# Second attention: row sums from a column of ones, normalised once per four query tiles

### What does this kernel compute?

```python
QKV = x @ qkv.T
Q, K, V = jnp.split(QKV, 3, axis=-1)
q, k, v = (a.reshape(B, S, 16, 8) for a in (Q, K, V))
q, k = _apply_rope(q, cos, sin), _apply_rope(k, cos, sin)
...
scores = jnp.einsum('bhsd,bhtd->bhst', q, k) / math.sqrt(8.0)
scores = scores * mask
scores = jnp.where(scores == 0.0, -jnp.inf, scores)
attn = jax.nn.softmax(scores, axis=-1)
out = jnp.einsum('bhst,bhtd->bhsd', attn, v).transpose(0, 2, 1, 3).reshape(B, S, D)
return out @ wo.T
...
x = x + _layernorm(_L1_attn_ref(_layernorm(x), L1_attn_qkv, L1_attn_wo))
```

### What was edited?

V1 gets a ninth column of ones for each head, so that the product with the values gives the row sums in one more row of pO for each head. The accumulator of the exponential, the reciprocals, the spread and the transpose per group go; VectorE copies pO to attn1T as it is. Once per chunk of four query tiles (16 items) there are two more rounds of transposes: in "D" TensorE picks the sums out of attn1T with a matrix of four columns, and VectorE takes 16 reciprocals for each partition; GpSimd spreads them over 4 x 128 columns; in "F" TensorE transposes them, and ScalarE copies them to SBUF; then GpSimd multiplies the chunk of attn1T in place. D comes 22 and F 26 items after the first of its chunk, but for the last chunk. Some buffers move (V1, Zb, parts1), and two waits follow from that.

```diff
+CHUNK = 4
+SUMS_AT, FACTORS_AT = 22, 26
...
+    c[:, C_SUMS:C_SUMS + HPG] = i[:, None] == np.arange(HPG) * (P // HPG) + DH1
...
+                for q in range(self.chunks):
+                    if step == min(CHUNK * heads * q + SUMS_AT, self.n + QUEUED + 1):
+                        self.add(step, "D", q, ["dve"])
+                    if step == min(CHUNK * heads * q + FACTORS_AT, self.n + QUEUED + 2):
+                        self.add(step, "F", q, ["act"])
...
+        spread1 = [wo0s[:, CHUNK * s:CHUNK * (s + 1), :] for s in range(2)]
+        factor1 = [w1s[:, :, :].rearrange("p s f -> p (s f)"), w2s[:, :, :, :].rearrange("p s c d -> p (s c d)")]
...
-                sp.wait_ge(A[1]["n"], (half + 1) * ST)
+                sp.wait_ge(normed, (half + 1) * (ST // CHUNK))
...
+            def normalise(q):
+                plan = L[1]
+                c, b, first = plan.chunk(q)
+                pool.wait_ge(A[1]["cp_dve"], q + 1)
+                if q >= 2:
+                    pool.wait_ge(A[1]["t"], plan.side("F", q - 2) + 1)
+                pool.tensor_copy(
+                    spread1[q % 2].rearrange("p t (h w) -> p t h w", h=HPG),
+                    rden[:, q % 2, :].rearrange("p (t h o) -> p t h o", t=CHUNK, o=1).to_broadcast([P, CHUNK, HPG, P // HPG]))\
+                    .then_inc(sums_spread, 1)
+                values = attn1T[:, b, c, first * P:(first + CHUNK) * P]
+                pool.wait_ge(A[1]["cp_act"], plan.side_copied("F", q))
+                pool.wait_ge(A[1]["n"], CHUNK * (q + 1))
+                pool.tensor_tensor(values, values, factor1[q % 2], ALU.mult).then_inc(normed, 1)
...
                 if what == 4:
-                    return nc.scalar.copy(V1[:, j * TPB:(j + 1) * TPB, :], p)
+                    return nc.scalar.copy(V1[:, j * TPB:(j + 1) * TPB, :, 0:DH1],
+                                          p.rearrange("p (t h d) -> p t h d", t=TPB, h=HEADS))
...
-            def factors_out(a, g):
-                act.wait_ge(a["o"], g + 1)
-                nc.scalar.copy(rs[:, g % 2, :], pO[:, P:2 * P]).then_inc(a["rs"], 1)
...
+                        if what == "F":
+                            if args >= 2:
+                                act.wait_ge(normed, args - 1)
+                            nc.scalar.copy(factor1[args % 2], pT[r % TBANKS][:, :]).then_inc(a["cp_act"], 1)
+                            continue
...
-                            total = den[:, g % 4, h:h + 1]
-                            if g >= 4 and h == 0:
-                                act.wait_ge(a["rd1"], g - 3)
+                            total = None
...
-                        dve.wait_ge(a["rs"], g + 1)
-                        nc.vector.tensor_tensor(put(*plan.order[g]), pO[:, 0:P], rs[:, g % 2, :], ALU.mult).then_inc(a["n"], 1)
+                    dve.wait_ge(a["o"], g + 1)
+                    nc.vector.tensor_copy(put(*plan.order[g]), pO[:, 0:P]).then_inc(a["n"], 1)
...
-                def reciprocals(g):
-                    dve.wait_ge(a["p"], (g + 1) * plan.heads)
-                    nc.vector.reciprocal(rden[:, g % 2, 0:plan.heads], den[:, g % 4, 0:plan.heads]).then_inc(a["rd1"], 1)
-                def spread(g):
-                    dve.wait_ge(a["rd1"], g + 1)
-                    if g >= 2:
-                        dve.wait_ge(a["o"], g - 1)
-                    nc.vector.tensor_copy(
-                        rdb[:, g % 2, :].rearrange("p (h w) -> p h w", h=plan.heads),
-                        ...
...
+                        if what == "D":
+                            dve.wait_ge(a["t"], r + 1)
+                            if args >= 2:
+                                dve.wait_ge(sums_spread, args - 1)
+                            nc.vector.reciprocal(rden[:, args % 2, :], pT[r % TBANKS][:, 0:CHUNK * HPG]).then_inc(a["cp_dve"], 1)
+                            continue
...
-                if k == 1:
-                    pe.wait_ge(a["rd"], g + 1)
-                    nc.tensor.transpose(pO[:, P:2 * P], rdb[:, g % 2, :], ident)
...
-                            v, rows = V1[:, b * ST + kt, head * DH1:(head + 1) * DH1], slice(h * w, h * w + DH1)
+                            v, rows = V1[:, b * ST + kt, head, :], slice(h * w, h * w + DH1 + 1)
...
+                            elif what == "D":
+                                c, b, first = plan.chunk(args)
+                                pe.wait_ge(a["n"], CHUNK * (args + 1))
+                                for t in range(CHUNK):
+                                    m = nc.tensor.matmul(pT[r % TBANKS][:, t * HPG:(t + 1) * HPG],
+                                                         attn1T[:, b, c, (first + t) * P:(first + t + 1) * P], sums, start=True, stop=True)
+                            elif what == "F":
+                                pe.wait_ge(sums_spread, args + 1)
+                                for t in range(CHUNK):
+                                    m = nc.tensor.transpose(pT[r % TBANKS][:, t * P:(t + 1) * P], spread1[args % 2][:, t, :], ident)
```

More of the change, by code:

```diff
@@ L61 @@
 REGION = 160
-C_IDENT, C_CAUSAL, C_UPPER, C_IOTA, C_END = 0, 128, 256, 384, 392
+C_IDENT, C_CAUSAL, C_UPPER, C_IOTA, C_SUMS, C_END = 0, 128, 256, 384, 392, 396
 def constant_table():
@@ L115, in __init__ @@
         self.at_step = [[] for _ in range(self.n + 8)]
+        self.chunks = 0 if project else len(self.order) // CHUNK
         self.copied = {"act": 0, "dve": 0}
@@ L151, in side, with chunk @@
         return next(r for r, (w, a, _) in enumerate(self.rounds) if (w, a) == (what, args))
+    def chunk(self, q):
+        c, b, _ = self.order[CHUNK * q]
+        first = min(qt for _, _, qt in self.order[CHUNK * q:CHUNK * (q + 1)])
+        return c, b, first
     def side_copied(self, what, args):
@@ L235, in build @@
         attn1T = at(0, "attn1T", [P, B, G1, S])
[L236 to L239, removed]
+        V1 = at(40, "V1", [P, NT, HEADS, DH1 + 1])
+        Zb = [at(kib, f"Zb{n}", [P, S], BF16) for n, kib in enumerate((32, 34, 49))]
+        Sm = at(52, "Sm", [P, NMASK, S])
+        parts1 = at(152, "parts1", [P, PARTS, S], BF16)
         QS = at(64, "QS", [P, B, HPG, S], BF16)
@@ L248, in build @@
         xn2 = at(152, "xn2", [P, ST, D])
-        rdb = at(128, "rdb", [P, 2, P])
-        rs = at(129, "rs", [P, 2, P])
         wo1s = at(130, "wo1s", [P, D])
@@ L272, in build @@
         ident = cst[:, C_IDENT:C_IDENT + P]
+        sums = cst[:, C_SUMS:C_SUMS + HPG]
         den0 = sb("den0", [P, 2, HPC, ST])
@@ L275, in build @@
         factorsT = sb("factorsT", [HPC * ST, P])
-        den = sb("den", [P, 4, HPG])
-        rden = sb("rden", [P, 2, HPG])
+        rden = sb("rden", [P, 2, CHUNK * HPG])
         nmax = sb("nmax", [P, 4])
@@ L340, in build @@
         split_step, wide_ready, ld_wo1 = sem("split_step"), sem("wide_ready"), sem("ld_wo1")
-        names = ["s", "mx", "z", "p", "t", "cp_act", "cp_dve", "rd1", "rd", "o", "rs", "n"]
+        names = ["s", "mx", "z", "p", "t", "cp_act", "cp_dve", "o", "n"]
         A = [{n: sem(f"a{k}_{n}") for n in names} for k in range(2)]
@@ L344, in build @@
         pO_cleared = sem("pO_cleared")
+        sums_spread, normed = sem("sums_spread"), sem("normed")
+        ones_ready = sem("ones_ready")
         rope_cos, rope_sin, rope_done, part_a, part_v, part_stored = sem("rope_cos"), sem("rope_sin"), sem("rope_done"), sem("part_a"), sem("part_v"), sem("part_stored")
@@ L643, in _ @@
                     power_of(2, 1, j)
+                if b == 0:
+                    pool.memset(V1[:, :, :, DH1:DH1 + 1], 1.0).then_inc(ones_ready, 1)
+                else:
+                    normalise(0)
                 pool.wait_ge(ld_rot, 32)
@@ L650, in _ @@
                     pool.tensor_tensor(rotated(i, 1), rotated(i, 1), sin[:, :], ALU.mult).then_inc(rope_sin, 1)
+            for q in range(1, L[1].chunks):
+                normalise(q)
             powers(3)
@@ L689, in part @@
                 if j == 0:
-                    act.wait_ge(rope_done, i + 1)
+                    act.wait_ge(rope_done, i + 1 if i < 2 else 4)
                 else:
@@ L744, in exponential @@
                                              accum_out=total).then_inc(a["p"], 1)
-                for i in range(plan.n + QUEUED + 1):
-                    if k == 1 and plan.ends_group(i - QUEUED):
-                        factors_out(a, plan.group(i - QUEUED))
+                for i in range(plan.n + QUEUED + 3):
                     if k == 0:
@@ L936, in outputs @@
                 def outputs(g):
[L938 to L943, removed]
-                        dve.wait_ge(a["rs"], g + 1)
-                        nc.vector.tensor_tensor(put(*plan.order[g]), pO[:, 0:P], rs[:, g % 2, :], ALU.mult).then_inc(a["n"], 1)
+                    dve.wait_ge(a["o"], g + 1)
+                    if k == 0 and g % ST == 0 and g > 0:
+                        copy_turned(g // ST - 1)
```

(31 more changed lines are left out.)

### What did one profiled run look like?

The page is one execution under the profiler, slowest core; times in us unless marked ns, Lnnn a source line. Parts: engine busy times, 40 slices in busy tenths (PEclk is TensorE's granted clock), DMA queues, the critical chain, the costliest instruction groups (busy, mean ns, idle before and its releaser), DMA issues.

```text
span 1218.3 us, 27937 instructions
## 1 busy us (share of the span) xinstructions
PE 1101.8 (90%) x10106; PEld 835.3 (69%) x10106; DVE 862.1 (71%) x2486; ACT 814.3 (67%) x1915; POOL 349.4 (29%) x345
## 2 busy tenths in 40 slices
PE   5999999999999999999899995988888888888866
PEld 3787878888878788889577663665556556556645
DVE  6655656565656565656423647999999999999964
ACT  3666676667666666750234443998889989989943
POOL 1884645546464545504000302010000000000033
PEclk8999999999999999999699996997999999999989
DMA  6222222222232232200111044022310202100001
GB/s 164 60 70 65 75 62 60 58 77 67 60 75 72 71 77 71 70 20 21 40 35 36 27 142 62 1 41 88 66 30 17 45 2 45 31 16 6 2 5 35
DMA packets 35322, 62.87 MB, mean 52 GB/s; under 512 B 4811, under 2 KB 18147, under 8 KB 35187
## 3 DMA queue, kind: packets, MB, share of 16 engines
q1 hardware_dynamic: 35186, 61.09, 20.7%
HBM read 27.39 MB, written 7.47 MB: 29 GB/s over the span
## 4 chain that ended last, share of the span: by engine, by line
PE 57%; DVE 18%; issue 11%; ACT 6%; POOL 5%; DMA 2%; SPq 1%; ACTq 0%; POOLq 0%; DVEq 0%
PE pT L1295 12%; PE pO L1218 12%; PE pS L1256 10%; DVE Zb L973 9%; PE pS L1362 5%; PE pT L1166 3%; ACT probs L742 3%; DVE Sm L988 3%; PE pT L1375 3%; PE pS L1330 2%; PE pT L1170 2%; ACT PT L722 1%; PE pS L1461 1%; DVE stats L833 1%; POOL Kl L609 1%
## 5 line engine op out<-in xcount | busy, mean ns | idle before, releaser
L1295 PE MATMUL pT<-cst,probs 128*128 128x128 f32 x2304 | 367.1, 286 | 53.7 <-ACT probs L742 50.5
L1295 PEld LDWEIGHTS pT<-cst,probs 128*128 128x128 f32 x2304 | 255.9, 142 | 148.5 <-ACT probs L742 100.1
L742 ACT ACTIVATE probs<-probs,nmax 128x128 f32<-128x128 f32 (+7 forms) x256 | 198.7, 776 | 130.5 <-DVE nmax L983 129.6
L722 ACT COPY PT<-pT 128x512 f32<-128x512 f32 (+3 forms) x576 | 263.8, 481 | 15.5 <-PE pT L1295 14.5
L983 DVE CUSTOM_DVE_ANT_0 probs<-pS,causal_wide 128x128 f32<-128x128 f32 (+7 forms) x256 | 192.2, 751 | 91.4 <-PE pS L1256 83.8
L1218 PE MATMUL pO<-PT,V 128*64 128x128 f32 (+1 forms) x4608 | 233.4, 281 | 1.9 <-DVE attnT L942 1.1
L742 ACT ACTIVATE probs<-Sm,nmax 128x128 f32<-128x128 f32 (+7 forms) x256 | 199.5, 779 | 51.3 <-DVE nmax L988 46.4
L1218 PEld LDWEIGHTS pO<-PT,V 128*64 128x64 f32 (+1 forms) x4608 | 181.2, 114 | 35.5 <-issue 20.1
L973 DVE TENSOR_SCALAR Zb<-pS 128x128 bf16<-128x128 f32 (+7 forms) x256 | 192.7, 753 | 12.8 <-PE pS L1262 12.4
L988 DVE CUSTOM_DVE_ANT_0 Sm<-pS,Zb 128x128 f32<-128x128 f32 (+7 forms) x256 | 193.4, 755 | 4.5
L566 POOL TENSOR_TENSOR rstd<-rstd,power 128x4 f32<-128x4 f32 x32 | 32.6, 1019 | 533.3 <-DVE rstd L840 533.3
(11 more groups left out here) (189 smaller groups left out, 1337.9 us busy)
## 6 DMA issues: line engine op xcount, KB each, us to landing
wq_t<-factors SPq DMA_DIRECT2D x32, 256.0 KB, 4.0
Qs<-Ql SPq DMA_DIRECT2D x30, 256.0 KB, 3.8
Kh<-Kh SPq DMA_DIRECT2D x30, 256.0 KB, 3.6
Kl<-Kl SPq DMA_DIRECT2D x30, 256.0 KB, 4.6
split_q<-parts SPq DMA_DIRECT2D x18, 256.0 KB, 3.5
KS<-split_k SPq DMA_DIRECT2D x24, 192.0 KB
QS<-split_q SPq DMA_DIRECT2D x8, 512.0 KB
w1s<-in_w SPq DMA_DIRECT2D x16, 128.0 KB, 2.3
```

Source lines behind the costliest of these rows:

```text
L722: nc.scalar.copy(PT[:, g % 2, h, k0 * P:(k0 + nk) * P], pT[r % TBANKS][:, 0:nk * P])\
L742: nc.scalar.activation(probs[:, i % NPROB, 0:n], src[:, 0:n], ACT.Exp, bias=nmax[:, i % 4:i % 4 + 1], scale=-1.0, accum_out=total).then_in ...
L1295: m = nc.tensor.transpose(pT[r % TBANKS][:, kt * P:(kt + 1) * P], probs[:, item % NPROB, (k0 + kt) * P:(k0 + kt + 1) * P], ident)
```

### How fast was the old version?

| | |
|---|---|
| time, median of 3 runs | 1220.84 us (1219.69 to 1224.03) |
| span of the profiled execution | 1218.3 us |
| busy: PE, DVE, ACT, POOL | 1101.8, 862.1, 814.3, 349.4 us |
| ACT exponentials, second attention, 760 to 1130 us | x220, 177.2 us, mean 805 ns |
| ACT reads of their accumulator, same stretch | x220, 42.0 us, mean 191 ns |
| ACT copies of the transposed exponentials, same stretch | x340, 151.5 us, mean 482 ns |
| ACT copies pO to rs, same stretch | x55, 13.8 us, mean 250 ns |
| PE transposes of rdb, same stretch | x55, 15.7 us, mean 285 ns |
| DVE multiplications pO by rs, same stretch | x56, 15.7 us, mean 281 ns |
| DVE copies of pO in the first attention | x122, 34.2 us, mean 281 ns |

### Did it help?

The kernel now needs 1.1% more time.

The changed kernel takes 1234.89 us (median of four runs, 1231.4 to 1240.69) where the kernel before takes 1220.26 on the same chip: slower, ratio 1.0114, interval 1.0076 to 1.0152. The profiled execution is the fastest of the four.

A forecast was written before the change was run, and what follows sets the result against it. VectorE was taken to set the pace in the second attention, busy 48.07 of 50 us. The terms -9 - 4 + 2 + 3 + 2 summed to -6 us, giving 1215 us, range 1206 to 1224.

The forecast's parts named there:

- 9 by the spread copies: Second attention, VectorE: only the spread copy shows in the period, 0.14 us each; 64 removed gain 9 us.
- 4 by a relieved ScalarE: Second attention, short tiles: ScalarE loses accumulator reads and factor copies; 4 of about 12 us VectorE idle time return.
- 7 us added: Second attention and its end: reciprocals 2 us, VectorE waits with clumped TensorE work 3, serial chain 2.
- waits of VectorE for the sums and TensorE's clumped extra work, 3 us: Second attention: VectorE waits for sums computed after TensorE's transposes, plus TensorE's extra work on short tiles; 3 us added.
- 16 reciprocals included: Second attention, VectorE: 16 added reciprocals at about 0.14 us each, 2 us added.
- The end: Ahead of the output projection: a serial chain of sums, reciprocal, spread and transposes adds 2 us.
- the later gather hides: Output projection, second half: its later gather costs nothing, as its matmuls start at 1166.37, its statistics at 1169.98.
- The rival that was named: Second attention: VectorE waits 1 us per sum, as long for scores; 1244 us worst, 1228 half hidden; slower: chance 0.15.

### Why was the prediction wrong?

**What was forecast.** 1215 us, faster by half a per cent: 13 us taken away (9 by the spread copies, 4 by a relieved ScalarE), 7 us added. Measured were 1234.9.

**The main cause** is the work that the change adds: for each chunk of four query tiles a round of matmuls on TensorE that picks the sums and one that transposes the factors, with a reciprocal, a spread and a multiplication between and behind them. With all of it left out the kernel took 1209.3 us, where the kernel before took 1221.5 in the same comparison. So the change takes away 12.3 us and puts 25.6 in.

**What the removal brings: right.** Three small VectorE operations of 167, 227 and 281 ns went or were exchanged in each group, but on long tiles only 0.13 us of each group's time went with them. The reciprocal had run in the gap in which the second pass waits for the mask, and the output copy takes as long as the multiplication did. Durations would have promised 25 us (0.167 + 0.227, 64 times); starts of the same operation, one period apart, gave 9, and the kernel without rounds showed 12.3. In a chunk of long tiles the removal gave 0.5 us, which is four spread copies; in chunks of short tiles it gave 0.7 and 1.1, and the surplus there fits the relief of ScalarE, which no run took apart. The Trainium skill, page "VectorE: DVE Perf Modes", section "Rules for kernel authors", advises to minimise the number of operations because each is followed by a drain. Here the number alone was no measure: an operation that filled a dependent gap cost 0.00 us of a 2.40 us period.

**The step that failed: the term "waits of VectorE for the sums and TensorE's clumped extra work, 3 us".** By the medians it measured about 22 us (25.6 less the 3.6 of the last chunk, 16 reciprocals included, which were put at 2 more). In the profiled executions the rounds make the stretch from the first mask of the stage to the last 17.9 us longer (406.7 to 424.6 us); the rest of the 22 is not placed, but that execution is 3.5 us faster than the median of the changed kernel's runs. The rounds cost most where tiles are short. There VectorE needs 0.80 us for an item of 256 keys, and a sums round holds TensorE 0.95 us. The next scores stand behind the round on TensorE, and VectorE behind the scores. The timeline of the changed kernel in a chunk of short tiles:

```profile
867.20 0.42 DVE L990 TENSOR_SCALAR Zb<-pS 128x256 bf16<-128x256 f32 x1
...
867.41 0.95 PE L1313 MATMUL pT<-cst,attn1T 128*128 128x4 f32 x8
...
868.34 0.22 PE L1277 MATMUL pS<-causalb,identb 128*128 128x128 bf16 x1
868.40 0.26 DVE L1036 RECIPROCAL rden<-pT 128x16 f32<-128x16 f32 x1 [0.32 <-PE pT L1313]
868.59 0.42 DVE L990 TENSOR_SCALAR Zb<-pS 128x256 bf16<-128x256 f32 x1
...
872.12 0.55 DVE L990 TENSOR_SCALAR Zb<-pS 128x384 bf16<-128x384 f32 x1
872.59 1.06 PE L1318 MATMUL pT<-cst,wo0s 128*128 128x128 f32 x4
...
874.12 0.56 DVE L990 TENSOR_SCALAR Zb<-pS 128x384 bf16<-128x384 f32 x1 [0.84 <-PE pS L1277]
```

From mask to mask are 1.39 us at the sums and 2.00 at the factors. But from 869 us on TensorE's clock stood at half here. The same four masks in a later chunk, at full clock, and then in the kernel without rounds:

```profile
968.78 0.42 DVE L990 TENSOR_SCALAR Zb<-pS 128x256 bf16<-128x256 f32 x1
970.18 0.42 DVE L990 TENSOR_SCALAR Zb<-pS 128x256 bf16<-128x256 f32 x1
...
973.32 0.55 DVE L990 TENSOR_SCALAR Zb<-pS 128x384 bf16<-128x384 f32 x1
974.39 0.55 DVE L990 TENSOR_SCALAR Zb<-pS 128x384 bf16<-128x384 f32 x1
```

```profile
861.22 0.42 DVE L988 TENSOR_SCALAR Zb<-pS 128x256 bf16<-128x256 f32 x1
862.02 0.42 DVE L988 TENSOR_SCALAR Zb<-pS 128x256 bf16<-128x256 f32 x1
...
865.04 0.55 DVE L988 TENSOR_SCALAR Zb<-pS 128x384 bf16<-128x384 f32 x1
866.11 0.55 DVE L988 TENSOR_SCALAR Zb<-pS 128x384 bf16<-128x384 f32 x1
```

So at full clock the sums cost 0.60 us between these masks (1.40 instead of 0.80) and the factors nothing (1.07 both times; 0.19 at the mask behind). In the first timeline the scores end at 868.56, and the reciprocal's 0.32 us of waiting for the sums ends just before; without it the mask, at 868.59, would have waited for the scores anyway. The Trainium skill, page "TensorE: Matmul & The Clock Gate", Part 3, "What overlaps and what doesn't", says that matmuls start and end in program order; the trace agrees, with the scores behind the round.

By such periods at full clock, a cycle of four chunks (short, long, long, short tiles) takes 99.2 us before, 96.4 without rounds and 99.4 after the change. So the rounds take back 3.0 us per cycle, 0.9 and 1.2 of them in the chunks of short tiles, 0.1 and 0.8 in those of long ones. That is between 11 and 12 us over the 15 chunks whose rounds fall among the items, and at full clock that part about breaks even. With the rounds of all but the last two chunks moved to tiles of 512 keys or more the kernel took 1225.3 us: 9.6 less at the same work.

**The part that was not in the sum: TensorE's clock.** Of the 17.9 us some 6 are not seen at full clock. Right behind a sums round on short tiles, at 869 and 1070 us, the granted clock fell from 1.00 to 0.50 (1.2 GHz) for about 7 us. TensorE was not idle there by its rows: 3.50 us busy in the 4 around the first fall, in which the sums round, matmuls of 4 columns, counts as busy. Where it fell, the factors' round took 1.06 us instead of 0.60, and the cycle's first chunk 18.6 and 18.5 us instead of 16.5; a chunk with a third fall, at 1094 us, took 34.1 instead of 32.5. These three differences, at the same work in the same execution, are 5.8 us. The kernel without the last chunk's rounds does the same work from first to last mask and took 429.9 us for it, with a clock of 0.94 in the stage from 762 us on against 0.97 in the changed kernel. Four runs of the changed kernel follow the clock: 1231.4, 1232.5, 1237.3 and 1240.7 us at mean clocks of 0.959, 0.955, 0.951 and 0.946; before, and without rounds, the mean over the runs was 0.965 and 0.966. The kernel without rounds lost 0.6 us to one fall in the same way. So the clock carries between 5 and 6 us of the profiled execution's loss.

Rounds on short tiles come with such falls. The cycle's first chunk occurs three times in an execution. The clock fell in it twice in the changed kernel, twice without the last chunk's rounds, three times with the sums rounds alone, and once with the matrix that picks the sums widened from 4 to 128 columns; it fell in none of nine in the three kernels that have no round there (before, without rounds, and with the rounds on long tiles). These are single executions. What in the rounds lowers the clock stays open. In two of the falls it was down 0.4 and 0.8 us before the sums round began. With the widened matrix the clock stayed at 1.00 in the two places above, averaged 0.962, and the kernel took 1229.5 us, but it fell in two others, and from first to last mask only 1.0 us was saved. The Trainium skill's page "TensorE: Matmul & The Clock Gate", Part 1, describes the two levels and ties them to TensorE's recent activity; the rows here show the two levels, and falls in a stretch in which the profile counts TensorE as busy.

**The end: right in kind, short in size.** 2 us were forecast for the serial chain ahead of the output projection; with the last chunk's rounds left out 3.6 came back by the medians, and 3.3 from the last mask to the end of the profiled executions. The sums' matmuls alone took 1.83 us there at half clock. That the later gather hides held.

**The rival that was named came nearest.** A full microsecond of wait for the 16 sums and as much for delayed scores, half of it hidden, gave 1228 us in the prediction. The delayed scores came true. The wait for the sums stayed small, 1.7 us in four waits between 760 and 1130 us, and the clock was in neither, so that 1228 lies near 1234.9 in part by luck. TensorE's busy share, 84% in the stretch that the prediction read, could not tell it apart: before the change it was 80% in the chunk of short tiles from 1060 us and 86% in the chunk of long ones behind it. What counted was the length of the round against that of an item.

### What carries over to other kernels?

Cost work that is added to an engine off the critical path at the place where it lands: where an item of the pacing engine is about as short as the added piece (0.80 and 1.07 us here against 0.95), an in-order queue hands most of the piece to the pacing engine. Cost work that is taken away by the period between two starts of the same operation, with and without it, not by its duration. Batching 64 small steps into 16 large ones did not make the stalls rarer (25 waits for scores instead of 14 between 760 and 1130 us), and the last batch has nothing to hide behind.

### What did the runs show of the hardware?

A multiplication by a matrix of 4 columns is hardly cheaper for TensorE than one of 128: a round's eight matmuls took 0.95 us with 4 columns and 1.06 with 128, at full clock; their eight weight loads alone took 0.97 us.

GpSimd's in-place multiplication slowed a VectorE addition from SBUF to SBUF that started while it ran, 1.77 us instead of 1.22. All four kernels with the multiplication there show 1.77 in that place, and the three without it 1.22. In the timeline of the changed kernel:

```profile
827.67 1.22 DVE L960 TENSOR_TENSOR rot<-rot 128x1024 f32<-128x1024 f32 x1
830.10 1.27 POOL L664 TENSOR_TENSOR attn1T<-attn1T,w2s 128x512 f32<-128x512 f32 x1 [8.69 <-ACT w2s L755]
830.68 1.77 DVE L960 TENSOR_TENSOR rot<-rot 128x1024 f32<-128x1024 f32 x1
```

VectorE's passes that read PSUM showed no such thing: one over 768 keys that ran beside a GpSimd multiplication at 939 us took 0.96 us, like its neighbours. So this contention is no part of the main loss.
